# Expert layers computed turned, with w1 brought per row tile

**Profiler page.** The page is one execution under the profiler, slowest core; times in us unless marked ns, Lnnn a source line. Parts: engine busy times, 40 slices in busy tenths (PEclk is TensorE's granted clock), DMA queues, the critical chain, the costliest instruction groups (busy, mean ns, idle before and its releaser), DMA issues.

```text
span 1101.7 us, 18895 instructions
## 1 busy us (share of the span) xinstructions
PE 830.8 (75%) x5472; PEld 508.8 (46%) x5473; DVE 672.4 (61%) x2537; ACT 508.2 (46%) x1296; POOL 428.4 (39%) x495
## 2 busy tenths in 40 slices
PE   4679886598298882089761878889889899918977
PEld 3546664457166662067560223334334333315767
DVE  4634443865834445755483677888888887374544
ACT  4322222405032220576610147677677677657651
POOL 1046664200156661611152554674674733241100
PEclk9989999696599996599886569889889899768998
DMA  5811111202011123000004332421322400000002
GB/s 145 245 42 39 41 39 35 64 1 77 7 36 40 43 44 79 0 1 1 1 1 55 45 46 32 60 30 32 60 31 32 60 4 2 2 0 1 1 1 77
DMA packets 53406, 42.71 MB, mean 39 GB/s; under 512 B 9861, under 2 KB 48722, under 8 KB 53328
## 3 DMA queue, kind: packets, MB, share of 16 engines
q1 hardware_dynamic: 45920, 30.96, 14.0%
q0 software_dynamic: 4992, 9.32, 3.2%
q10 hardware_dynamic: 2416, 1.48, 0.7%
HBM read 18.27 MB, written 11.40 MB: 27 GB/s over the span
## 4 chain that ended last, share of the span: by engine, by line
PE 53%; DVE 16%; ACT 10%; issue 8%; DMA 6%; POOL 3%; ACTq 1%; SPq 1%; DVEq 0%; POOLq 0%
PE psum L1402 6%; PE psum L754 6%; PE psum L768 4%; PE psum L1387 4%; DMA arena<-xhat_rows,gather_row 3%; PE psum L1342 3%; PE psum L1180 3%; ACT arena L1551 3%; PE psum L717 3%; PE psum L1143 2%; PE psum L759 2%; PE psum L1152 2%; PE psum L1374 2%; DVE cst L1460 2%; DVE half_stats L439 2%
## 5 line engine op out<-in xcount | busy, mean ns | idle before, releaser
L1460 DVE CUSTOM_DVE_ANT_0 cst<-psum,rot 128x512 bf16<-128x512 f32 (+3 forms) x512 | 222.9, 486 | 72.3 <-PE psum L1374 66.4
L1551 ACT ACTIVATE arena<-psum 128x512 f32<-128x512 f32 (+1 forms) x384 | 178.0, 533 | 70.2 <-PE psum L1387 64.0
L650 DVE TENSOR_SCALAR arena<-psum,gate_b1T 128x128 f32<-128x128 f32 x312 | 87.9, 344 | 142.3 <-PE psum L759 142.3
L1374 PE MATMUL psum<-arena 48*128 48x512 bf16 (+3 forms) x512 | 122.8, 333 | 41.3 <-DMA arena<-cut 23.5
L806 POOL DMA_INDIRECT arena<-xhat_rows,gather_row x78 | 75.9, 974 | 156.1 <-DVE scatter_row L638 131.3
L1387 PE MATMUL psum<-arena 51*128 51x512 bf16 (+3 forms) x512 | 115.4, 322 | 13.3 <-ACT arena L1551 8.2
L1638 POOL TENSOR_SCALAR_AFFINE_SELECT arena<-arena 128x384 f32<-128x384 f32 x128 | 63.8, 523 | 136.2 <-ACT arena L1551 136.1
L812 POOL DMA_INDIRECT result_rows<-arena,scatter_row x78 | 77.9, 999 | 76.5 <-DVE arena L658 58.4
L754 PE MATMUL psum<-arena 128*128 x156 | 90.6, 664 | 21.3 <-ACT arena L690 17.7
L1402 PE MATMUL psum<-arena 128*32 128x512 f32 (+3 forms) x1024 | 102.1, 498 | 1.9 <-POOL arena L1641 1.9
L768 PE MATMUL psum<-arena 128*128 x624 | 86.8, 282 | 0.0
(11 more groups left out here) (252 smaller groups left out, 1708.2 us busy)
## 6 DMA issues: line engine op xcount, KB each, us to landing
arena<-cut SPq DMA_DIRECT2D x180, 64.0 KB
xhat_rows<-xh SPq DMA_DIRECT2D x16, 256.0 KB, 2.3
arena<-result_rows SPq DMA_DIRECT2D x8, 512.0 KB, 6.0
x<-in_L_attn_x SPq DMA_DIRECT2D x4, 512.0 KB, 7.9
arena<-in_L_ffn_w SPq DMA_DIRECT2D x1, 2048.0 KB, 9.2
out<-x SPq DMA_DIRECT2D x4, 512.0 KB, 3.2
arena<-xhat_rows,gather_row POOLq DMA_INDIRECT x78, 2.5
result_rows<-arena,scatter_row POOLq DMA_INDIRECT x78, 2.3
```

The lines of the kernel that those rows point to most:

```text
L650: last = nc.vector.tensor_scalar(hidT[:, k % 2, c, :], bank[4 + k % 2][:, c * P:c * P + P], b1T[:, bass.ds(e * FC + c, 1)], 0.0, ALU.add, ...
L1374: mm = pe.matmul(to[:, col:col + (k + 1) * P], q_stack[b % STACKS][rows, h, k * P:k * P + P], k_stack[b % STACKS][rows, h, 0:(k + 1) * P], ...
L1460: last = nc.vector.tensor_tensor_reduce(masked_scores[:, number % 2, col:col + n_keys], frm[:, col:col + n_keys], mask[:, S - n_keys:], 1. ...
L1551: nc.scalar.activation(prob_e[g % 2][:, j, first:last], bank[MAX_BANKS + number % EXP_BANKS][:, 0:last - first], ACT.Exp, scale=DH ** -0.5 ...
```

**Old kernel.**

| what | value |
|---|---|
| median of three runs | 1099.68 us (1099.1 to 1103.64) |
| profiled execution, its span | 1103.44 us, 1101.7 us |
| busy PE, DVE, ACT, POOL | 830.8, 672.4, 508.2, 428.4 us |
| first expert stage, first gather issued to last scatter's end | 60.11 to 188.85 us |
| second expert stage, the same | 298.48 to 424.90 us |
| granted clock at 100 to 160 us, at 312 to 400 us | 1.00, 1.00 |
| bytes moved at 100 to 130 us | 42 GB/s |
| chain of waits, 60 to 420 us | PE L754 18.3%, PE L768 12.9%, DMA of the gather 10.1%, issue 8.9%, PE L759 7.1% |

**Reference program.**

```python
x = hidden_states.reshape(-1, h)                 # 4096 tokens of 128
gate_probs = jax.nn.softmax(x @ gate_w.T, axis=-1)
expert_idx = jnp.argmax(gate_probs, axis=-1)
expert_w = jnp.take_along_axis(gate_probs, expert_idx[:, None], axis=1)[:, 0]
out = jnp.zeros_like(x)
for e in range(8):
    ye = jax.nn.relu(x @ w1[e] + b1[e]) @ w2[e] + b2[e]     # 128 -> 512 -> 128
    sel = (expert_idx == e)[:, None]
    out = out + jnp.where(sel, ye * expert_w[:, None], 0.0)
...
x = x + 0.5 * _L0_ffn_ref(_layernorm(x, axis=-1), ...)      # expert stage
x = x + _L0_attn_ref(_layernorm(x, axis=-1), ...)           # a linear scan
x = x + 0.5 * _L0_ffn_ref(_layernorm(x, axis=-1), ...)      # expert stage, same weights
x = x + 0.5 * _L1_ffn_ref(_layernorm(x, axis=-1), ...)
x = x + _L1_attn_ref(_layernorm(x, axis=-1), ...)
x = x + 0.5 * _L1_ffn_ref(_layernorm(x, axis=-1), ...)
```

**Modification.** The loops are written out on all engines. The up layer is computed turned: w1's tile is the stationary operand and the turned tokens move, so the hidden layer comes out with its 512 columns on partitions, in four matmuls, and the four transposes and ScalarE's copy ahead of them are gone. VectorE applies bias and ReLU to two quarters, ScalarE to the other two. w1 no longer lies whole in SBUF: SyncE reads a tile's expert and brings its 256 KB to a ring of six. TensorE runs two tiles deep instead of three, and the down layer's wait for the result copy is one tile looser. GpSimd issues the gather of tile j+6 ahead of the scatter of tile j.

```diff
--- before.py
+++ after.py
@@ -150,7 +150,7 @@
             return v.rearrange(f"p ({' '.join(names)}) -> p {' '.join(names)}", **dict(zip(names[1:], shape[1:]))) if len(shape) > 1 else v
 
 
-        w1 = arena2[:, 0:4096].rearrange("p (e f) -> p e f", e=E)
+        w1_tile = carve(arena2, 0, (AHEAD, F))
         w2 = arena2[:, 4096:8192].rearrange("p (e c d) -> p e c d", e=E, c=FC)
         b2rows = arena2[:, 10240:10752].bitcast(BF16)
         ones3 = sb("ones3", [P, P], BF16)
@@ -298,7 +297,6 @@
 
         def late_loads(sp):
 
-            sp.dma_start(w1[:], a["L0_ffn_w1"].rearrange("e d f -> d e f")).then_inc(w1_in, 16)
             sp.dma_start(w2[:], a["L0_ffn_w2"].rearrange("e (c f) d -> f e c d", f=P)).then_inc(w2_in, 16)
 
             sp.wait_ge(bias_cut, 1)
@@ -534,8 +532,9 @@
 
         FFN_COUNTS = dict(v=0, normed=BY_SCALAR, normed_v=BY_VECTOR, turned=T, xT_ready=B, gated=B, log_ready=1, exp_ready=1,
                           one_ready=1, ranked=1, hot_ready=T, tile_ready=1, inverted=1, rows_ready=1, expert_ready=1, g_turned=ROWS,
-                          xgT=ROWS, h_mm=ROWS, h_out=ROWS, h_turned=ROWS, hT_ready=ROWS, y_mm=ROWS, y_ready=ROWS)
+                          xgT=ROWS, h_mm=ROWS, hT_ready=ROWS, hT_ready_a=ROWS, y_mm=ROWS, y_ready=ROWS)
         RING_COUNTS = dict(stored=[16 * 4] * 2, gathered=[16 * len(range(i, ROWS, AHEAD)) for i in range(AHEAD)],
+                           staged=[16 * len(range(i, ROWS, AHEAD)) for i in range(AHEAD)],
                            scattered=[16 * len(range(i, ROWS, 3)) for i in range(3)], back=[16] * 4)
         ffn_sems = {k: sem(f"f_{k}") for k in FFN_COUNTS}
         ffn_rings = {k: [sem(f"f_{k}{i}") for i in range(len(v))] for k, v in RING_COUNTS.items()}
@@ -544,7 +543,7 @@
         def ffn(n):
 
             s, at = ffn_sems, {k: v * stages[:n].count("f") for k, v in FFN_COUNTS.items()}
-            stored, gathered, scattered, back = (ffn_rings[k] for k in RING_COUNTS)
+            stored, gathered, staged, scattered, back = (ffn_rings[k] for k in RING_COUNTS)
             after_finish[n] = lambda dve, g: normalise_vector(dve, n, s, at, g, stored, at["stored"])
             for k, counts in RING_COUNTS.items():
                 at[k] = [v * stages[:n].count("f") for v in counts]
@@ -558,6 +557,22 @@
                         sp.dma_start(rows[:, GT * i + TB * h:GT * i + TB * h + TB, :], xh[:, 4 * h:4 * h + 4, :]).then_inc(stored[h], 16)
                 if n == stages.index("f"):
                     late_loads(sp)
+
+                sp.wait_ge(s["expert_ready"], at["expert_ready"] + 1)
+
+                def stage(j, k):
+                    if j >= AHEAD:
+                        sp.wait_ge(s["h_mm"], at["h_mm"] + j - (AHEAD - 1))
+                    e = sp.value_load(expert_of[0:1, bass.ds(j, 1)], min_val=0, max_val=E - 1)
+                    sp.dma_start(w1_tile[:, k, :], a["L0_ffn_w1"][bass.ds(e, 1)].rearrange("o d f -> d (o f)")).then_inc(staged[k], 16)
+
+                for j in range(AHEAD):
+                    stage(j, j)
+                for i in range(1, 6):
+                    for k in range(AHEAD):
+                        stage(6 * i + k, k)
+                for j in range(36, ROWS):
+                    stage(j, j - 36)
                 for q in range(3):
                     sp.wait_ge(scattered[q], at["scattered"][q] + 16 * (ROWS // 3))
                 for q in range(4):
@@ -645,9 +660,9 @@
                 dve.wait_ge(s["expert_ready"], at["expert_ready"] + 1)
                 def hidden(j, k):
                     e = dve.value_load(expert_of[0:1, bass.ds(j, 1)], min_val=0, max_val=E - 1)
-                    dve.wait_ge(s["h_turned"], at["h_turned"] + j + 1)
-                    for c in range(FC):
-                        last = nc.vector.tensor_scalar(hidT[:, k % 2, c, :], bank[4 + k % 2][:, c * P:c * P + P],
+                    dve.wait_ge(s["h_mm"], at["h_mm"] + j + 1)
+                    for c in range(FC // 2):
+                        last = nc.vector.tensor_scalar(hidT[:, k % 2, c, :], bank[2 + k % 2][:, c * P:c * P + P],
                                                        b1T[:, bass.ds(e * FC + c, 1)], 0.0, ALU.add, ALU.max)
                     last.then_inc(s["hT_ready"], 1)
 
@@ -663,7 +678,8 @@
                         result(6 * i + k, k, 16 * (2 * i + k // 3))
 
                 hidden(0, 0)
-                peeled(dve, 0, 6, six)
+                for i in range(6):
+                    six(i)
                 for j in range(36, ROWS):
                     if j + 1 < ROWS:
                         hidden(j + 1, j + 1)
@@ -690,18 +706,26 @@
                     nc.scalar.copy(xgT[:, k % 2, :], bank[k % 2][:, 0:P]).then_inc(s["xgT"], 1)
 
                 def hidden(j, k):
+                    e = act.value_load(expert_of[0:1, bass.ds(j, 1)], min_val=0, max_val=E - 1)
                     act.wait_ge(s["h_mm"], at["h_mm"] + j + 1)
-                    nc.scalar.copy(hid[:, k % 2, :], bank[2 + k % 2][:]).then_inc(s["h_out"], 1)
-
+                    for c in range(FC // 2, FC):
+                        last = nc.scalar.activation(hidT[:, k % 2, c, :], bank[4 + k % 2][:, c * P:c * P + P], ACT.Relu,
+                                                    bias=b1T[:, bass.ds(e * FC + c, 1)])
+                    last.then_inc(s["hT_ready_a"], 1)
+
+                act.wait_ge(s["expert_ready"], at["expert_ready"] + 1)
                 tokens(0, 0)
-                with act.Fori(0, 6) as i:
+                tokens(1, 1)
+                hidden(0, 0)
+                for i in range(6):
                     for k in range(6):
-                        tokens(6 * i + k + 1, k + 1)
-                        hidden(6 * i + k, k)
+                        tokens(6 * i + k + 2, k + 2)
+                        hidden(6 * i + k + 1, k + 1)
                 for j in range(36, ROWS):
+                    if j + 2 < ROWS:
+                        tokens(j + 2, j + 2)
                     if j + 1 < ROWS:
-                        tokens(j + 1, j + 1)
-                    hidden(j, j)
+                        hidden(j + 1, j + 1)
 
             def tensor(pe):
                 if n == stages.index("f"):
@@ -738,7 +762,6 @@
 
                 pe.wait_ge(s["rows_ready"], at["rows_ready"] + 1)
                 pe.wait_ge(s["expert_ready"], at["expert_ready"] + 1)
-                pe.wait_ge(w1_in, 16)
                 pe.wait_ge(w2_in, 16)
                 pe.wait_ge(biasrow_in, 16 * 3)
 
@@ -749,49 +772,44 @@
                 def expert(j):
                     return pe.value_load(expert_of[0:1, bass.ds(j, 1)], min_val=0, max_val=E - 1)
 
-                def up(j, k, e):
+                def up(j, k, have):
+                    pe.wait_ge(staged[k % AHEAD], at["staged"][k % AHEAD] + have)
                     pe.wait_ge(s["xgT"], at["xgT"] + j + 1)
-                    pe.matmul(bank[2 + k % 2][:], xgT[:, k % 2, :], w1[:, bass.ds(e, 1), :], start=True, stop=True).then_inc(s["h_mm"], 1)
-
-                def turn_hidden(j, k):
-                    pe.wait_ge(s["h_out"], at["h_out"] + j + 1)
                     for c in range(FC):
-                        last = pe.transpose(bank[4 + k % 2][:, c * P:c * P + P], hid[:, k % 2, c * P:c * P + P], ident)
-                    last.then_inc(s["h_turned"], 1)
-
-                def down(j, k, e):
+                        last = pe.matmul(bank[(2 if c < FC // 2 else 4) + k % 2][:, c * P:c * P + P], w1_tile[:, k % AHEAD, c * P:c * P + P], xgT[:, k % 2, :],
+                                         start=True, stop=True)
+                    last.then_inc(s["h_mm"], 1)
+
+                def down(j, k):
+                    e = expert(j)
+                    if j >= 2:
+                        pe.wait_ge(s["y_ready"], at["y_ready"] + j - 1)
+                    pe.matmul(bank[6 + k % 2][:, 0:D], ones3[:], b2rows[:, bass.ds(e * D, D)], start=True, stop=False)
                     pe.wait_ge(s["hT_ready"], at["hT_ready"] + j + 1)
-                    if later(j):
-                        pe.wait_ge(s["y_ready"], at["y_ready"] + j)
-                    pe.matmul(bank[6 + k % 2][:, 0:D], ones3[:], b2rows[:, bass.ds(e * D, D)], start=True, stop=False)
+                    pe.wait_ge(s["hT_ready_a"], at["hT_ready_a"] + j + 1)
                     for c in range(FC):
                         last = pe.matmul(bank[6 + k % 2][:, 0:D], hidT[:, k % 2, c, :], w2[:, bass.ds(e, 1), c, :],
                                          start=False, stop=(c == FC - 1))
                     last.then_inc(s["y_mm"], 1)
 
-                for j in range(3):
-                    turn_in(j, j, 16)
-                    if j >= 1:
-                        up(j - 1, j - 1, expert(j - 1))
-                    if j >= 2:
-                        turn_hidden(j - 2, j - 2)
+                turn_in(0, 0, 16)
+                turn_in(1, 1, 16)
+                up(0, 0, 16)
 
                 def six(i):
-                    e = {}
```

(34 more changed lines are left out.)

**Estimate beforehand.** GpSimd's 2.58 us a tile was to bound both expert stages. Each stage summed to 11 + 98 + 1 = 110 us, saving 19 and 16 us, counted as 31 for stalls: 1069 us, between 1054 and 1090.

**After the run.** New time over old: 0.9565, so faster.

The changed kernel takes 1051.97 us (median of nine runs, 1049.44 to 1054.61) against 1100.41 us for the kernel before (ten runs): a ratio of 0.9565, 95% interval 0.954 to 0.959, or 48.4 us by the medians. The profiled execution took 1053.27 us, its span is 1051.5 us (before: 1101.7).

The account below looks back on a forecast made before the run.

Parts of the forecast that it names:

- GpSimd's 2.58 us a tile: Expert stages: a scatter (1.00 + 0.31 us) and a gather (0.97 + 0.30) per tile should set the pace after the change.
- the fill: Each expert stage, first gather to first scatter: 13.3 us before, put at 11 us without copy and turn.
- Thirty-eight tiles at 2.58 give 98: Each expert stage, first scatter to last: 38 tiles at GpSimd's 2.58 us, 98 us of the 110 us sum.
- The allowance for stalls: Both expert stages: some stalls will remain, so savings of 19 and 16 us were counted as 31 us.
- the lower end of the range: Whole kernel: the forecast of 1069 us was to lie between 1054 and 1090 us; 1054 is this end.
- the gather behind the scatter: Expert stages before: a gather is issued only behind a scatter, which waits for the tile's result; no separate size given.
- the turn of the hidden layer behind ScalarE's copy: Expert stages before: TensorE's four transposes of the hidden layer, 0.60 us a tile, wait for ScalarE's copy.
- no longer wait behind results: Expert stages after: gathers were claimed not to wait for tile results any more; no separate size given.
- w1's transfers cost nothing: Expert stages: 256 KB of w1 a tile, about 100 GB/s, has over ten us to land in six buffers; counted as nothing.

**Why the prediction was right in its direction and mechanism, and wrong in its size.**

**The main cause.** In the kernel before, a gather was issued only behind a scatter, the scatter waited for its tile's result, and the gathered rows were transposed in front of the down layer three tiles on: a closed circuit, 8.80 us for three tiles where the chain of waits shows it whole, and in the mean 3.08 us a tile. In the changed kernel GpSimd issues gather and scatter back to back with 0.30 us between them, 2.59 us a tile, and waits for no other engine from the first scatter to that of tile 32. Exchanging the order of those two instructions alone, with nothing else of the change, took the stream of 32 tiles between those two scatters from 98.67 to 83.01 us in the first stage, where the whole change has 82.83, and the kernel to 1070.87 us. The rest of the change without that exchange brought the stream to 82.78 us too, and the kernel to 1058.01 us: there the circuit is opened by TensorE's order, two tiles deep, or by its shorter work, and which of the two does it was not run apart. What the two parts do not share is mostly the end of a stage, told below.

**That GpSimd's 2.58 us a tile would set the pace** was right. The trace has 2.59, and when 16 of the 39 gathers of each stage were left out, the kernel fell to 1024.69 us. The Trainium skill, in "Perfetto Trace Analysis", section "Optimizing DMA Performance", names this among the ways of being DMA-bound: the issuing engine's sequencer track is solid with DMA instructions, and the window shown there is the making of descriptors and not the movement of data. In the first half the trace agrees: in that stretch GpSimd's track has instructions of 0.97 to 1.01 us with gaps of 0.30 or 0.31 us and nothing else, while the DMA engines were busy for 0.55 of 100 to 130 us. What the instruction does in its 1.00 us no run here shows.

**The step that failed is a term of the sum.** The prediction added up a stage as 11 us from the first gather to the first scatter (the fill), 98 us from the first scatter to the last, and 1 us for the last: 110 us. "Thirty-eight tiles at 2.58 give 98" charges every scatter with a gather beside it. But seven gathers are issued before the first scatter, and the last six scatters have none beside them. From the first to the last scatter 91.68 us passed, 82.83 for the 32 tiles with a gather and 8.85 for six without: 6.3 us less in each stage than the term. The fill was 12.0 us, which takes one back. So a stage took 104.6 us and not 110.

**The allowance for stalls was the second error.** The sum gave a saving of 35 us for the two stages, which was cut to 31 because some stalls would remain. None did between the first scatter and that of tile 32. With 12.6 us for the two terms and 4 for the stalls, less 2 for the fills, 31 becomes the 46 us by which the two stages grew shorter. That alone is some 1054 us, the lower end of the range; the other 2 us, which put 1051.97 below it, lie outside the two stages, in code that the change does not touch.

**What held TensorE back was named only half right.** The prediction named two waits: the gather behind the scatter, and the turn of the hidden layer behind ScalarE's copy. The first is the circuit. That gathers "no longer wait behind results" goes too far: the gather of tile j+6 still stands behind the scatter of tile j-1 and so behind its result, but the circuit now holds five tiles instead of three. The second did not hold the pace: with both the copy and the four transposes left in, and only the gather moved, the stream ran at GpSimd's pace. What the rest of the change (the shorter TensorE work, its order, the share of VectorE that ScalarE took, the loops) is worth shows at the end: with the gather moved alone the first stage's drain, from the scatter of tile 32 to the last one's end, was 14.16 us, with the whole change 9.82 (before, 16.79; with the loops alone written out, 16.50). At best TensorE then needs 2.00 us a tile (with gathers left out) instead of 2.41 (with the gather moved alone), so that it can be further ahead when the gathers end; how much of the 4.34 us is due to that was not run apart.

**That w1's transfers cost nothing** was right for the pace. They raise the traffic from 42 to 155 GB/s at 100 to 130 us, and the kernel with the gather moved alone, which has none of them, runs the first stage's stream in 83.01 us against 82.83.

**The causes overlap.** By the two stages, moving the gather alone gave 33.2 us, everything but moving the gather gave 41.4, the loops alone 7.6, and all together 46.0. They do not add up, because after either of the first two GpSimd sets the pace until the gathers end.

**What to carry to other kernels.**

Follow a ring of buffers once around, through every engine's program order, and count how many tiles fit in the circuit: its length divided by that count is a floor, and a ring of six is worth only three tiles if the reader transposes three tiles early and the refill stands behind the result. Moving the refill in front of the wait for the result costs two lines. When a floor is set by an engine's instructions, count the instructions between the first and the last event; a price per tile also charges those that were already issued in the fill.

**What was not expected of the hardware.**

Two scatters in the changed kernel's chain of waits suggest that scatters land later while w1's tiles are moving, one in the stream and the last one, when the traffic is over (start us, us, what):

```profile
105.68 3.23 DMA result_rows<-arena,scatter_row
...
163.73 2.11 DMA result_rows<-arena,scatter_row
```

The runs do not show it. A chain picks late ones, the kernel before has 2.08 us for its last scatter too, and with the scatter put back ahead of the gather, under the same traffic of w1 (151 GB/s at 100 to 130 us), the median of the scatters whose landing the profile tells is 2.3 us, as in the kernel before. To GpSimd the late one cost nothing: its next instruction came 0.30 us behind.

Writing hardware loops out moved the kernel by 7.4 us although no engine's instruction stream was the limit: part of the delay sat in the circuit, between a transpose that had waited and the matmul behind it (0.59 to 0.74 us in the loop, 0.39 to 0.42 written out), where TensorE reads the tile's expert into a register. In the changed kernel that reading stands with the down layer, and the up layer begins as the transpose ends (157.14 + 0.33 to 157.47 us in its chain of waits).
